# A new emission order for a four-layer gated network: the second and third group-ternary weight matrices move one stage earlier

## What was changed

No instruction of the computation is added or removed; `T`, `SHIFT` and the other numbers of the order are all replaced, `tp_g7u` takes a distance of its own for the quarters of the second and third matrix, and the counts of `WARM` differ. Relative to the stages around them nearly all places keep their order. Two differ: the second matrix (n = 1), whose quarters were planned from s4 + 4.5 into attention, now stands at 200.6 to 217, ahead of s4 (217.7) and among the value products (vp, from 208.9); the third (n = 2), planned at 253.8 to 270.4 and so in s5 (254.71), takes the place that the second had, from s4 + 4.6 into attention.

```diff
-T = dict(..., s3=179.25, s4=215.19, sa=230.04,
-         s5=254.71, s6=268.51, s7=316.94, kp=162.35, vp=209.86, f6=219.94, c7=276.09, ...
-         ..., g7=(142.87, 216.1, 250.2))
+T = dict(..., s3=162.05, s4=217.7, sa=236.27,
+         s5=269.04, s6=290.3, s7=305.19, kp=145.11, vp=208.94, f6=222.13, c7=290.24, ...
+         ..., g7=(125.58, 197.01, 218.69))
...
-STATE, CHUNK, GROUP, PAIR = 1.96, 1.47, 0.99, 1.09
+STATE, CHUNK, GROUP, PAIR = 1.88, 1.47, 1.33, 1.08
-KS, KN, GS = 1.23, 3.59, 1.8
-KP, VP, G7, C7 = 2.86, 1.3, 5.53, 3.96
-G7D = 2.44
-WARM = dict(start=12, conv=10, dt=2, soft=8, hT=3, own=9, gu5=1, quant5=11, six=1, dn7=11)
+KS, KN, GS = 0.85, 3.83, 1.45
+KP, VP, G7, C7 = 2.86, 1.36, 5.4, 2.98
+G7D, G7B = 3.78, 5.45
+WARM = dict(start=17, conv=11, dt=1, soft=4, hT=2, own=3, gu5=0, quant5=14, six=6, dn7=6)
...
-        tp_g7u = lambda n, j: tp_g7(n) + 3.6 + G7 * j
+        tp_g7u = lambda n, j: tp_g7(n) + 3.6 + (G7B if n else G7) * j
```

More of the change, by code:

```diff
@@ L52 @@
 ORDER1 = list(range(NCR, NC1)) + list(range(NCR))
[L54 to L72, removed]
@@ L73 @@
-STATE, CHUNK, GROUP, PAIR = 1.96, 1.47, 0.99, 1.09
-S2H, S2F = 14.42, 1.05
-KS, KN, GS = 1.23, 3.59, 1.8
-KP, VP, G7, C7 = 2.86, 1.3, 5.53, 3.96
-G7D = 2.44
-WARM = dict(start=12, conv=10, dt=2, soft=8, hT=3, own=9, gu5=1, quant5=11, six=1, dn7=11)
+T = dict(s0=-14.9, st=23.51, sx=103.51, h1=103.27, wb=119.22, s1=109.29, s2=135.57, s3=162.05, s4=217.7, sa=236.27,
+         s5=269.04, s6=290.3, s7=305.19, kp=145.11, vp=208.94, f6=222.13, c7=290.24, r1=107.26, wb7=(11.53, 93.43, -204.2),
+         t3=(-3.44, 23.83, 102.46, 106.77, 119.81, 136.84), g7=(125.58, 197.01, 218.69))
@@ new lines @@
+SHIFT = {"act.keys": 1.36, "dve.attention": -1.62, "dve.maxima": 0.11, "act.group_ternary": 0.57, "act.copy7": 2.04,
+         "act.attention": -5.94, "sp.later": -7.26, "act.s1": 0.58, "pe.s1": 0.52, "dve.s2": -0.14, "pe.values": -0.41,
+         "dve.first_norm": -5.77, "act.s2": 3.23, "sp.raw": 3.25, "pool.swiglu": -0.19, "pool.s0": 5.24, "pe.routing": -2.6,
+         "act.s0": 0.39, "sp.experts": -8.46, "pool.keys": 0.53, "dve.routing": -3.45, "dve.group_ternary": 0.8,
+         "dve.s1": -0.4, "pool.h1": 1.71, "pe.wide": -1.93, "pe.s4": -0.78, "dve.weights2": 15.78, "pe.s5": -0.92,
+         "dve.s0": 0.36, "pool.s4": 1.48, "act.values": 1.98, "act.s5": 7.3, "pe.scores": -0.44, "act.routing": -1.18,
+         "act.s4": -0.19, "pe.swiglu": -0.53, "act.s6": -0.3, "pool.group_ternary": -0.13, "pe.feature_attention": -1.67,
+         "act.weights": 1.27, "dve.feature_attention": 2.53, "pe.group_ternary": -0.79, "pe.attention": -1.71,
+         "dve.s4": 2.93, "dve.weights": -0.08, "pool.s6": -4.62, "pe.s6": 4.12, "pool.s2": -2.33, "pe.first_norm": 2.23,
+         "act.outs": 1.0, "dve.gains": -6.4, "dve.swiglu": -0.23, "pool.s5": -8.13, "pool.attention": -2.37,
+         "act.first_norm": 2.14, "pe.s2": 0.31, "dve.keys": 0.1, "act.feature_attention": -0.62, "pe.s0": -0.75,
+         "pool.s1": -8.86, "pe.transposed": 0.31, "dve.ternary": -0.71, "pe.keys": -0.84, "dve.s6": 1.5, "pe.ternary": 0.03,
+         "act.swiglu": 1.38, "dve.s5": -2.31, "pe.outs": 0.49, "dve.denominators": -1.11, "pe.down": 0.57,
+         "pool.sequence": -0.45, "act.ternary": -0.17, "act.wide": -1.56, "act.sequence": 0.25, "dve.sequence": -0.21,
+         "pe.sequence": 0.7, "dve.casts": 1.65}
@@ L81 @@
+STATE, CHUNK, GROUP, PAIR = 1.88, 1.47, 1.33, 1.08
+S2H, S2F = 14.41, 1.03
+KS, KN, GS = 0.85, 3.83, 1.45
+KP, VP, G7, C7 = 2.86, 1.36, 5.4, 2.98
+G7D, G7B = 3.78, 5.45
+WARM = dict(start=17, conv=11, dt=1, soft=4, hT=2, own=3, gu5=0, quant5=14, six=6, dn7=6)
 class Order:
```

## The program it belongs to

```python
x = x + tanh(g_xattn[0]) * L0_xattn(ctx, ln(x), ...)     # s0: state-space scan
x = x + tanh(g_ffn[0])   * L0_ffn(ln(x), ...)            # s1: 8 experts, top 2, and a shared one
x = x + tanh(g_xattn[1]) * L1_xattn(ln(x), fside, ctx)   # s2: SmoothQuant int8 linear layers
x = x + tanh(g_ffn[1])   * L1_ffn(ln(x), ...)            # s3: SwiGLU, ternary weights
x = x + tanh(g_xattn[2]) * L2_xattn(ln(x), ctx, ...)     # s4 (queries), kp, vp (keys, values), sa (attention)
x = x + tanh(g_ffn[2])   * L2_ffn(ln(x), ...)            # s5: BitLinear, int8 activations, ternary weights
x = x + tanh(g_xattn[3]) * L3_xattn(ln(x), ctx, ...)     # f6 (weights of the feature attention), s6
x = x + tanh(g_ffn[3])   * L3_ffn(ln(x), ...)            # g7 (ternary weights in groups of 64), s7: SwiGLU

# in L3_ffn, for w_gate_up and w_proj:
w = w_fp32.astype(bfloat16); w_g = w.reshape(-1, 64)
scale = clip(mean(abs(w_g), -1), 1e-8)
w_hat = clip(round(w_g / scale), -1, 1) * scale          # returned as w + (w_hat - w)
```

## Baseline

| | us |
|---|---|
| time, median of 3 | 263.89 (263.35 to 265.56) |
| profiled execution, its own time | 262.87 |
| its span on the slowest core (5) | 261.2 |
| busy: PE / VectorE / ScalarE / GpSimd | 200.1 / 179.2 / 142.7 / 91.8 |

### One profiled run, no edit

One profiled execution on the slowest core, in us unless ns is written; L12 is line 12 of the kernel. 1 busy time (PEld: TensorE's weight loads), 2 busy tenths in 40 slices (PEclk: granted clock), 3 DMA queues, 4 the chain that ended last, 5 costly groups with the idle time before them and its releaser, 6 DMA issues. The chain is left out here.

```text
span 261.2 us, 2959 instructions; the slowest of 8 cores (258.1 to 261.2 us)
## 1 busy us (share of the span) xinstructions
PE 200.1 (77%) x932; PEld 136.4 (52%) x932; DVE 179.2 (69%) x405; ACT 142.7 (55%) x268; POOL 91.8 (35%) x110
## 2 busy tenths in 40 slices
PE   8881467772999999924647889999899995718794
PEld 3450322221887888814314458379779972304392
DVE  4569999996836115389999885234589749789533
ACT  7589657797682566504141555775265455361442
POOL 4224557721001326244362341033647602540500
PEclk9998599999579999985596799999889999775978
DMA  7999900007984454300500000000280000000000
GB/s 155 317 325 335 330 25 3 0 0 228 303 292 120 129 152 116 128 1 3 161 0 0 1 0 3 0 0 4 85 316 0 3 0 0 3 1 1 0 0 20
DMA packets 4783, 23.24 MB, mean 89 GB/s; under 512 B 536, under 2 KB 664, under 8 KB 3104
## 3 DMA queue, kind: packets, MB, share of 16 engines
q1 hardware_dynamic: 4768, 23.06, 27.9%
HBM read 22.93 MB, written 0.13 MB: 88 GB/s over the span
## 5 line engine op out<-in xcount | busy, mean ns | idle before, releaser
L897 PE MATMUL bk<-hAT,ringT 128*128 128x256 f32 x112 | 28.9, 409 | 0.0
L897 PE MATMUL bk<-busy 128*128 128x512 bf16 x87 | 26.7, 458 | 1.2 <-DVE busy L1364 1.2
L476 POOL TENSOR_TENSOR ssm<-ssm 128x512 f32<-128x512 f32 x16 | 21.5, 1348 | 13.6 <-ACT ssm L726 13.6
L1576 DVE TENSOR_TENSOR t<-th,bk 128x256 f32<-128x256 f32 x19 | 8.0, 420 | 26.3 <-ACT th L766 26.3
L897 PEld LDWEIGHTS bk<-hAT,ringT 128*128 128x128 f32 x112 | 23.2, 208 | 3.6
L897 PE MATMUL bk<-ringT,ar 128*128 128x256 f32 x88 | 22.6, 382 | 0.1
L490 POOL TENSOR_TENSOR ar<-t,ar 128x256 f32<-128x256 f32 x11 | 9.9, 903 | 35.1 <-ACT ar L758 21.1
L897 PE MATMUL bk<-ssm,ident 128*128 128x512 f32 x34 | 18.9, 650 | 1.6 <-DVE ssm L1558 1.6
L1553 DVE TENSOR_TENSOR_SCAN ssm<-bk,ssm 128x512 f32<-128x512 f32 x16 | 19.3, 1207 | 0.0
L897 PE MATMUL bk<-ar,hAT 96*128 96x512 bf16 (+1 forms) x24 | 8.0, 413 | 14.5 <-DVE ssm L1558 9.1
L897 PE MATMUL bk<-stage,lead 128*128 128x512 f32 x32 | 18.1, 681 | 0.0
(11 more groups left out here) (331 smaller groups left out, 525.0 us busy)
## 6 DMA issues: line engine op xcount, KB each, us to landing
ringT<-in_w SPq DMA_DIRECT2D x14, 384.0 KB, 3.6
ssm<-in_wq SPq DMA_DIRECT2D x1, 2048.0 KB, 12.1
ringT<-in_wo SPq DMA_DIRECT2D x1, 2048.0 KB, 9.6
kT<-in_q3u SPq DMA_DIRECT2D x1, 1024.0 KB, 8.4
stage<-in_q7g SPq DMA_DIRECT2D x1, 1024.0 KB, 10.7
stage<-in_q7u SPq DMA_DIRECT2D x1, 1024.0 KB, 13.8
kT<-in_q3g SPq DMA_DIRECT2D x1, 1024.0 KB, 16.5
val<-in_q3d SPq DMA_DIRECT2D x1, 1024.0 KB, 20.9
```

The lines of the kernel that those rows point to most:

```text
L476: g.tensor_tensor(two(ssm_u[:, n % NU, :]), bcs[:, n % NB, :].unsqueeze(1).broadcast_to([P, 2, S]), sdu[:, :, :], ALU.mult).then_inc(*sig( ...
L897: return t_.matmul(dst, lhsT, rhs, start=start, stop=stop, skip_group_check=True)
L1576: v.tensor_tensor(out2, th[:, c % 2, :], bank[:, S:], ALU.mult).then_inc(*sig(K, "t2", c))
```

## Measured

New time over old: 0.9723, so faster.

The kernel after takes 256.31 us (median of 4, 256.09 to 256.60), the one before in the same session 264.69 us: a ratio of 0.9723, 95% interval 0.9699 to 0.9747. The span of the slowest core fell from 261.2 to 254.4 us. Now and then an execution is some per cent longer, with cores of one die at a lower granted clock; medians and ranges here leave such executions out.

The account below looks back on a forecast made before the run. It took VectorE to set the pace in s5 and s6, with TensorE nearly full at s4. From 263.9 us, 9.5 gained and 4 lost gave 258.4, said as 258; range 253 to 263.

Parts of the forecast that it names:

- s5: 7 us predicted: In s5, VectorE delays that leave with the third matrix, smaller holds included: 7 us gained.
- 1.3 us for six fewer warming matmuls: Between s5 and s6, three warming matmuls instead of nine give about 1.3 us back.
- 1 us for the last quarter of the third matrix: In s6, the residual was held by the third matrix's last quarter: 1 us gained.
- a cost of about 4 us predicted: At s4, where TensorE is nearly full, the second matrix ahead of it costs about 4 us.
- 3 predicted: Ahead of s4, value products wait behind the second matrix's first means and start near 166: 3 us lost.
- the signs of the third matrix: In s4, these signs stand ahead of the first square and cost 1.5 us.
- the means at 1 us in all: Ahead of s4, the second matrix's means take 1 us.
- The fewer warming matmuls were put at 1.4 us: Ahead of s4, the shorter warming gives 1.4 us.
- Attention, predicted unchanged: Attention has as much added work as before; no gain or cost given.
- The stages ahead of s4: The front stages keep their order: about zero, give or take 1 us.
- The way to a slower kernel that the prediction named: Exposed 2 us mean chains, s4 8 us later, last stages at half clock: 269 us; chance of slower 0.09.

## Looking back

### Why the prediction was right, and which of its terms were not

**The main cause.** The time fell from 264.69 to 256.31 us because the group-ternary work of the third matrix left s5, whose serial chain of small VectorE operations it had been interleaved with. With only the second and third matrix moved in the kernel before, s5 fell from 26.2 to 19.6 us and the kernel to 0.984 of its time; with only the third put back in the kernel after, s5 rose from 18.9 to 28.5 us and the kernel took 264.4 us, no less than the kernel before in that session (263.3). The changed counts of warming matmuls alone gave 0.997.

**s5: 7 us predicted, 7.3 measured.** The prediction added up the places where a VectorE operation of s5 ran later than its inputs allowed. That reading held: in the trace after, the first product waits for ScalarE (1.01 us) and the residual for TensorE (1.39 us), so VectorE ends neither. On core 5 the stage lost 2.4 us ahead of the first product, 3.3 between it and the end of the row sums, and 1.6 ahead of the residual. But not all of it is the third matrix's: moving the two matrices alone gave 6.6 us. The other 0.7 us fit a hold that the prediction did not name. Before, two rounding operations of the second matrix stood ahead of s5's layer norm, which started 1.19 us after the attention's residual (and as late behind the third matrix's, with the two matrices alone moved); after, it starts 0.52 us behind the residual. Before, then after:

```profile
214.39 0.41 DVE L1436 TENSOR_TENSOR tmpb<-tmpb,q7u 128x512 bf16<-128x512 bf16 x1
214.83 0.43 DVE L1438 TENSOR_TENSOR q7u<-q7u,tmpb 128x512 bf16<-128x512 bf16 x1
215.18 0.42 DVE L1395 BATCH_NORM_STATS2 lnbuf<-xo 128x6 f32<-128x256 f32 x1
```

```profile
217.61 0.43 DVE L1395 BATCH_NORM_STATS2 lnbuf<-xo 128x6 f32<-128x256 f32 x1
```

So the total of 7 us came out by two holds and not by the one that was counted.

**s6: 2.3 us predicted, 2.3 measured, but not as two separate savings.** The prediction counted 1.3 us for six fewer warming matmuls and 1 us for the last quarter of the third matrix. With the fewer warming matmuls alone s6 stayed at 5.2 us, since its residual stood behind that quarter, which waited for GpSimd. With the matrices alone moved it fell by 1.0 to 4.1; with both by 2.3. The saving by the warming existed only once the other hold was gone.

**s4: a cost of about 4 us predicted, 1.3 measured.** This is the term that was mis-sized. The direction was right: with the second matrix's means ahead of the value products, TensorE started them 2.3 us later relative to s3's residual (3 predicted), and s4's transposes 3.3 us later. Two things made the price smaller than predicted. First, the signs of the third matrix, put at 1.5 us because they stand ahead of the first square on ScalarE, cost nothing. From the transposes to the first sums of the squares it is 5.45 us in the kernel after, and 5.45 us with the third matrix put back into s5, where its signs do not stand there. In the meantime TensorE had two query products and the scores of the feature attention to do, as its timeline after shows without an idle gap:

```profile
177.10 2.05 PE L897 MATMUL bk<-hTO,ssm 128*128 128x128 f32 x16 [0.26 <-ACT hTO L823]
178.99 1.03 PE L897 MATMUL bk<-ringT 128*128 128x256 f32 x4
179.86 1.95 PE L897 MATMUL bk<-hTO,ssm 128*128 128x128 f32 x16
181.64 0.95 PE L897 MATMUL bk<-ones,ar 128*128 128x1 f32 x8
```

Second, the granted clock, which the prediction left out here. Before, seven of eight cores fell to the lower clock (1.2 GHz) at the first scores of the attention, after a wait of 0.47 us. The same eight matmuls took 3.08 us on core 5 and 1.97 us on core 4, which waited as long and stayed at the upper clock (2.4 GHz):

```profile
186.68 3.08 PE L897 MATMUL bk<-kT,ssm 128*128 128x256 f32 x8 [0.47 <-DVE rq L1792]
```

```profile
185.98 1.97 PE L897 MATMUL bk<-kT,ssm 128*128 128x256 f32 x8 [0.47 <-DVE rq L1792]
```

s4 with attention took 50.9 us or more on those seven cores and 49.8 us on core 4. After, no core fell, and all took 52.2 us. So at the upper clock the price of the change is 2.4 us, by that one core, and 1.1 us came back through the clock. In the new order with the old counts of warming matmuls seven cores fell as well, in the old order with the new counts six; with both new, none. Why is not shown.

The other terms were nearer. Transposes 3.3 us later do not cost 3.3 us: the last value product (1.02 us before) and the feature attention's projection (1.03 us), which the prediction did not name, now run before the transposes, and from the transposes to the first scores it is 13.95 us instead of 15.59. The two means between the values take 0.2 us each of TensorE's time (the prediction put the means at 1 us in all). The fewer warming matmuls were put at 1.4 us; with the old counts the kernel after starts s4's transposes 1.0 us later. Attention, predicted unchanged, takes 0.9 us longer at the upper clock, from the first scores to the residual (27.0 us against 26.15 on core 4 before). With only the third matrix put back into s5, s4 and attention took 51.0 us, with no core at the lower clock, so each of the two matrices costs this stretch about 1.2 us.

**The stages ahead of s4: zero, give or take 1 us, predicted; 1.5 us longer measured.** s3 is 0.4 us longer in all three kernels with the new order (13.1 against 12.7 us); the 0.2 us of s2 are less than the scatter of its cores (37.6 to 39.1 us). s0 and s1 took 111.8 to 112.1 us in the three kernels with 17 warming matmuls at the start, 110.8 to 111.1 in the three with 12. The count at the start fits that: in the traces of core 5 the first projection behind the zeros starts at 6.9 to 7.6 us with 17 and at 5.6 to 6.3 with 12. But the cores of one execution lie 0.7 to 2.7 us apart at the end of s1, and the count was not changed by itself, so this is read, not shown.

**The sum.** Predicted: 9.5 us gained (the three terms, 7, 1.3 and 1 us, add up to 9.3), 4 lost, 258 us. By the stage table: 9.6 us gained, 2.8 lost; the difference of the last residuals, 7.3 us, is a little more than that balance, as medians of stages do not add up exactly. Without the two errors, which had opposite signs (s4 2.7 us too dear, the front 1.5 us too cheap), the forecast would have been about 1.2 us lower. That they partly cancelled is luck, and 1.1 us of the first is the clock in the attention, which no term of the prediction held.

**The way to a slower kernel that the prediction named did not happen.** It had each of the four means wait for its own chain of about 2 us, and the last stages at the lower clock. In the trace after, only the second of the four means waits for an eviction, for 0.86 us, as no other TensorE work stands between it and the first; the values fill the rest. Nor did fewer warming matmuls leave the last stage at the lower clock in the new order: s7 took 12.1 us before and after in the median of the cores. In the old order they did: with the counts alone changed, s7 took 13.2 to 14.3 us on all eight cores.

### What to carry to other kernels

Filler work belongs where the engine that it loads most is idle, not where there is time in the stage as a whole: VectorE was the pace of s5 (26.3 of 32 us busy in s5 and s6) and nearly idle in s4 (8.7 of 23), so one matrix with 8.9 us of VectorE work cost 7 to 10 us there, and 1.2 us in s4 and attention (52.2 us with it, 51.0 with it put back into s5). To price such work, find in the timeline each operation of the serial chain that ran later than its inputs were ready, and add up those delays. Two waits that end at the same point are not two savings: taking the warming matmuls away saved nothing in s6 until the rounding behind it had gone. And stages are compared between cores at the same granted clock: 1.1 us of the price at s4 was hidden by matmuls that ran at the lower clock before and at the upper one after.

### What the runs showed of the hardware

**VectorE and GpSimd stretch one another.** Where the second matrix's quarters now run close together, ahead of s4, the same rounding operation takes 0.41 us alone and 1.37 beside GpSimd's products. GpSimd's own, 1.15 us alone, take up to 1.60. Kernel after, core 5, VectorE and then GpSimd:

```profile
170.75 1.37 DVE L1436 TENSOR_TENSOR tmpb<-tmpb,q7u 128x512 bf16<-128x512 bf16 x1
172.15 1.26 DVE L1438 TENSOR_TENSOR q7u<-q7u,tmpb 128x512 bf16<-128x512 bf16 x1
...
178.65 0.41 DVE L1436 TENSOR_TENSOR tmpb<-tmpb,q7u 128x512 bf16<-128x512 bf16 x1
```

```profile
170.24 1.60 POOL L553 TENSOR_TENSOR tmpb<-tmpb 128x512 bf16<-128x512 bf16 x1
171.91 1.22 POOL L556 TENSOR_TENSOR tmpb<-tmpb 128x512 bf16<-128x512 bf16 x1
```

The operation at 170.75 began while GpSimd's was running and ended 0.28 us after it (172.12 against 171.84); the one at 172.15 likewise (173.41 against 173.13). The Trainium skill, "SBUF — State Buffer", section "Who interferes with whom", says that a VectorE instruction with two SBUF inputs contends with a GpSimd instruction that reads SBUF, and that the port pair they share is an exclusive lock. This trace agrees: the VectorE operations end shortly after the GpSimd operation that they overlapped. In the run with the third matrix put back, s5's single-input quantizing operations were stretched as well, from 0.43 and 0.48 to 1.25 and 1.37 us; so what another engine's filler costs a serial chain is more than its own instructions.

**The granted clock of s7 differed from core to core within one execution.** The first 5 us of s7 in the kernel before, core 5 and then core 2 (length of the stretch; busy us and instructions of TensorE, its weight loads, VectorE, ScalarE and GpSimd; granted clock; DMA share; GB/s):

```profile
246.00:251.00 5.00, 3.38 (x18) 2.91 (x17) 1.85 (x7) 2.20 (x3) 0.55 (x1) 0.78 0.00 0
```

```profile
245.00:250.00 5.00, 3.37 (x25) 2.83 (x25) 1.87 (x8) 2.63 (x5) 0.55 (x1) 1.00 0.00 0
```

TensorE ran at its upper level (2.4 GHz) when s7's matmuls began on core 5, after waits of 0.69 and 0.93 us around its transposes, and fell to the lower one (1.2 GHz) after four of them: a 128x256 matmul then takes 0.41 instead of 0.28 us.

```profile
248.63 0.28 PE L897 MATMUL bk<-w,hTh 128*128 128x256 f32 x1
...
249.55 0.41 PE L897 MATMUL bk<-w,hTl 128*128 128x256 f32 x1
```

With the mean of 0.78 s7 took 13.2 us on core 5; at 1.00 it took 12.07 on core 2, with the same program. Three of eight cores were slow before and two after; all eight were (13.2 to 14.3 us) when the warming counts alone were changed, and none in the other three runs. So 1.1 to 1.3 us of a core's span differed by this alone within the execution before, and the stage table uses medians for that reason. The start of the attention, told above, is a second such place: 50.9 us on seven cores and 49.8 us on one. What decides it was not tried.
